# Mixture of experts behind attention: two rows per token gathered onto a residual on chip in place of additive scatters to the output

## What was changed

The tiles are ordered by rank and then by expert: first the tiles with rows 0 to 511 of each of the eight experts, then those with rows 512 to 1023, and so on. A tile's scaled rows (now scaled by ACT in four activations) are stored by one plain DMA to `rows_out`, an HBM array with the same slots as `rows_in`. The residual stays on chip in `xres`; for each block of 512 tokens GpSimd waits for as many stored tiles as the block needs, gathers the first and then the second row of each token with additive indirect DMAs (four each), and copies the block to the output. `rows_out` (71,680 rows of 128 floats) is cleared by 28 stores during attention. The token ids are gone from the rows; weights and biases of an expert are loaded by one DMA; the row buffers are a ring of six; the tile table is worked out with matmuls over 128 entries; all loops are written out.

```diff
 NBUF = 3
+N_GROUPS = N_TILES // NBUF
+REGION = CAP // TS
+DUMP = E * REGION
+OUT_ROWS = (DUMP + 4) * TS
+N_CLEAR = 28
+CLEAR = OUT_ROWS // P * D // N_CLEAR
+N_YROW = 6
...
+    rows_out = nc.dram_tensor("rows_out", (OUT_ROWS, D), F32, kind="Internal").ap()
+        xres = sb("xres", [P, NB * SUB, D])
...
@@ SyncE @@
+            def clear(n):
+                sp.dma_start(pieces[:, n * CLEAR:(n + 1) * CLEAR].rearrange("p (n w) -> p n w", w=TSUB * D),
+                             zeros.unsqueeze(1).to_broadcast([P, CLEAR // (TSUB * D), TSUB * D])).then_inc(s["clear_in"], 16)
+            for n in range(N_CLEAR):
+                clear(n)
+                if n % 4 == 3 and n // 4 + 2 < E:
+                    load_expert(n // 4 + 2)
...
+            def store_rows(t):
+                r = sp.value_load(tout[0:1, t:t + 1], min_val=0, max_val=DUMP * TS + (NBUF - 1) * TS)
+                after(sp, "yo_ready", t + 1)
+                sp.dma_start(rows_out[bass.ds(r, TS), :].rearrange("(p j) w -> p j w", p=P), yo[t % NBUF][:]
+                             ).then_inc(s[f"stored{t % NBUF}"], 16)
+            for t in range(N_TILES + NBUF):
+                if real(t + 1):
+                    load_rows(t + 1)
+                if real(t) and t > 0:
                     load_weights(t)
+                if real(t - NBUF):
+                    store_rows(t - NBUF)
...
@@ ScalarE @@
+            def weigh(t):
+                after(act, "wv_ready", t + 1)
+                after(act, f"stored{t % NBUF}", t // NBUF * 16, alone=True)
+                after(act, "yo_tr", t + 1)
+                for j in range(TSUB):
+                    last = nc.scalar.activation(yo[t % NBUF][:, j, :], TY[:, j * D:(j + 1) * D], ACT.Copy,
+                                                scale=wv[t % NBUF][:, j:j + 1])
+                last.then_inc(s["yo_ready"], 1)
...
+                    if c == 0 and real(t - 2):
+                        weigh(t - 2)
...
@@ GpSimd @@
-                after(pool, "yo_ready", t.no + 1, alone=True)
-                for j in range(TSUB):
                     nc.gpsimd.indirect_dma_start(
-                        out, bass.IndirectOffsetOnAxis(ap=tok[t.buf][:, j:j + 1], axis=0),
-                        yo[t.buf][:, j, :], None, compute_op=ALU.add).then_inc(s[f"summed{t.buf}"], 16)
+            def tiles_stored(b):
+                stored = pool.value_load(need_u[b:b + 1, 0:1], min_val=16, max_val=N_GROUPS * 16)
+                for k in range(NBUF):
+                    pool.wait_ge(s[f"stored{k}"], stored)
+                    pool.nop(nofuse=True)
+            def gather(b, k):
+                for j in range(SUB):
+                    nc.gpsimd.indirect_dma_start(
+                        xres[:, b * SUB + j, :], None, rows_out,
+                        bass.IndirectOffsetOnAxis(ap=slots[:, b, k, j:j + 1], axis=0),
+                        compute_op=ALU.add).then_inc(s[f"got{k}_{b % 2}"], 16)
+            def second(b):
+                after(pool, f"got0_{b % 2}", fills(b, 2) * (SUB * 16), alone=True)
+                gather(b, 1)
+            def leave(b):
+                after(pool, f"got1_{b % 2}", fills(b, 2) * (SUB * 16), alone=True)
+                nc.gpsimd.dma_start(batch(ov, b), batch(xres, b)).then_inc(s["out_in"], 16)
+            for b in range(NB - 1):
+                tiles_stored(b)
+                gather(b, 0)
+                if b > 0:
+                    second(b - 1)
+                if b > 1:
+                    leave(b - 2)
...
@@ VectorE @@
-            def weigh(t):
-                after(dve, "wv_ready", t.no + 1)
-                after(dve, f"summed{t.buf}", (t.fills - 1) * (TSUB * 16))
-                nc.vector.tensor_copy(tok[t.buf][:], tok_f[t.buf][:])
-                after(dve, "yo_tr", t.no + 1)
-                nc.vector.tensor_tensor(yo[t.buf][:], TY[:].rearrange("p (j d) -> p j d", j=TSUB),
-                                        wv[t.buf][:].unsqueeze(2).to_broadcast([P, TSUB, D]), ALU.mult).then_inc(s["yo_ready"], 1)
```

More of the change, by code:

```diff
@@ L81, in part @@
             return whole[:, at:at + widths[name]]
+        xres = sb("xres", [P, NB * SUB, D])
+        wres = sb("wres", [P, E, WBLOCK], F32R)
+        first_sb = sb("first_sb", [P, sum(FIRST.values())])
+        table_sb = sb("table_sb", [P, sum(TABLE.values())])
         wproj = part(first_sb, FIRST, "w_proj").rearrange("p (n d) -> p n d", n=N_PROJ)
         idn = part(first_sb, FIRST, "ident")
[L85 to L100, removed]
+        entry_e = part(table_sb, TABLE, "entry_e")
+        entry_from = part(table_sb, TABLE, "entry_from")
+        entry_val = part(table_sb, TABLE, "entry_val")
+        tile_no = part(table_sb, TABLE, "tile_no")
+        group_no = part(table_sb, TABLE, "group_no")
+        dump_row = part(table_sb, TABLE, "dump_row")
         bef16 = sb("bef16", [P, P], BF16)
@@ L137, in build @@
         msum = sb("msum", [P, E])
-        macc = sb("macc", [P, E])
-        macc16 = sb("macc16", [P, E], BF16)
+        cum16 = sb("cum16", [P, NB, E], BF16)
         rk = sb("rk", [P, SUB, E])
         slot_f = sb("slot_f", [P, TOP_K, SUB])
-        slots = [sb(f"slots{i}", [P, TOP_K, SUB], U32) for i in range(2)]
-        cnt = sb("cnt", [1, E])
+        slots = sb("slots", [P, NB, TOP_K, SUB], U32)
+        cum_sel = sb("cum_sel", [P, NB, E])
+        cum = sb("cum", [P, NB])
         fill_at = sb("fill_at", [1, E], U32)
[L147 to L153, removed]
+        val16 = sb("val16", [P, 2], BF16)
+        valid = sb("valid", [P, 1])
+        valid16 = sb("valid16", [P, 1], BF16)
+        pos = sb("pos", [P, 1])
+        pos1 = sb("pos1", [P, 1])
+        pick16 = sb("pick16", [P, N_TILES], BF16)
+        until = sb("until", [P, NB])
         trow_f = sb("trow_f", [1, N_TILES])
-        texp_f = sb("texp_f", [1, N_TILES])
+        tdump = sb("tdump", [1, N_TILES])
         trow = sb("trow", [1, N_TILES], U32)
+        tout = sb("tout", [1, N_TILES], U32)
         texp = sb("texp", [1, N_TILES], U32)
[L158 to L161, removed]
+        need = sb("need", [NB, 1])
+        need_g = sb("need_g", [NB, N_GROUPS])
+        need_s = sb("need_s", [NB, 1])
+        need_u = sb("need_u", [NB, 1], U32)
         attention = ExitStack()
@@ L167, in sa @@
             return attention.enter_context(nc.sbuf_tensor(name, shape, dt))
+        second_sb = sa("second_sb", [P, sum(SECOND.values())])
+        lrows = part(second_sb, SECOND, "lepe_rows").rearrange("p (t d) -> p t d", t=TAPS)
+        cosT = part(second_sb, SECOND, "cos_t")
+        sinT = part(second_sb, SECOND, "sin_t")
+        hmask = part(second_sb, SECOND, "head_mask")
+        wo = part(second_sb, SECOND, "w_o")
+        lb = part(second_sb, SECOND, "lepe_b")
+        gateT = part(second_sb, SECOND, "gate_t")
+        rankw = part(second_sb, SECOND, "rank_w").rearrange("p (j e) -> p j e", j=SUB)
+        reg0 = part(second_sb, SECOND, "region").rearrange("p (j e) -> p j e", j=SUB)
+        bef = part(second_sb, SECOND, "before")
+        wproj_h = sa("wproj_h", [P, N_PROJ, D], F32R)
+        wproj_l = sa("wproj_l", [P, N_PROJ, D], F32R)
+        wconv = sa("wconv", [P, TAPS, D])
+        wconv_h = sa("wconv_h", [P, TAPS, D], F32R)
+        wconv_l = sa("wconv_l", [P, TAPS, D], F32R)
         wraw = [sa(f"wraw{i}", [P, WPACK]) for i in range(2)]
-        xin = [sa(f"xin{i}", [P, SUB, D]) for i in range(2)]
-        xre = [sa(f"xre{i}", [P, SUB, D]) for i in range(2)]
         xn = sa("xn", [P, SUB, D])
@@ L249, in hbank, with on @@
         def hbank(t, c):
-            return HB[(t.buf * FC + c) % len(HB)]
+            return HB[(t * FC + c) % len(HB)]
+        def on(i, lag):
+            return 0 <= i - lag < NB
         def has_ln(i):
             return on(i, -2) or on(i, 2)
[L256 to L264, removed]
@@ L294, in build, with real, fills @@
-        xv = x.rearrange("(b j p) d -> p (b j) d", p=P, j=SUB)
[L295 to L301, removed]
+        def all_of(n):
+            return min(n, NB)
+        def real(t):
+            return 0 <= t < N_TILES
+        def fills(n, ring):
+            return n // ring + 1
@@ new lines, in x_arrived, with rows_of, rows_free, batch @@
+        def x_arrived(eng, b):
+            for g, (lo, hi) in enumerate(X_GROUPS):
+                if lo == b:
+                    after(eng, f"x_in{g}", 16, alone=True)
+        def rows_of(b):
+            return yrow[b % N_YROW]
+        def rows_free(eng, b):
+            after(eng, f"scat{b % N_YROW}", b // N_YROW * (SUB * TOP_K * 16), alone=True)
+        xv = x.rearrange("(b j p) d -> p (b j) d", p=P, j=SUB)
+        ov = out.rearrange("(b j p) d -> p (b j) d", p=P, j=SUB)
+        def batch(v, b, n=1):
+            return v[:, b * SUB:(b + n) * SUB, :]
@@ L385, in _ @@
-            tile_pipeline(sp, load_tile, 0)
+                r = sp.value_load(trow[0:1, t:t + 1], min_val=0, max_val=DUMP * TS)
+                after(sp, "x_tr", t - NBUF + 1)
```

(221 more changed lines are left out.)

309 lines of the change are left out of this document (109 added, 200 removed).

## The program it belongs to

```python
x = x + attn(layernorm(x), ...)              # x: (16, 512, 128)
h = layernorm(x)
gate_probs = softmax(h @ gate_w.T)           # 8 experts
top_v, top_i = top_k(gate_probs, 2)
comb_w = einsum('bsk,bske->bse', top_v, one_hot(top_i, 8))
out = zeros_like(h)
for e in range(8):
    z = silu(h @ w1[e] + b1[e])              # 128 -> 512
    y = z @ w2[e] + b2[e]                    # 512 -> 128
    out = out + y * comb_w[..., e:e + 1]
return x + out
```

## Where the time went without the edit

| what | value |
|---|---|
| time, median of 3 runs (lowest to highest) | 712.98 us (707.61 to 713.4) |
| time of the profiled execution, and its span | 713.53 us, 711.7 us |
| busy PE, DVE, ACT, POOL | 556.8, 482.9, 260.4, 454.5 us |
| mean granted clock of TensorE | 0.871 |
| moved by DMA | 93.65 MB |

### Profiler output for the unedited kernel

The page is one execution under the profiler, slowest core; times in us unless marked ns, Lnnn a source line. Parts: engine busy times, 40 slices in busy tenths (PEclk is TensorE's granted clock), DMA queues, the critical chain, the costliest instruction groups (busy, mean ns, idle before and its releaser), DMA issues. The chain is left out here.

```text
span 711.7 us, 11849 instructions
## 1 busy us (share of the span) xinstructions
PE 556.8 (78%) x2977; PEld 445.1 (63%) x2977; DVE 482.9 (68%) x1523; ACT 260.4 (37%) x502; POOL 454.5 (64%) x346
## 2 busy tenths in 40 slices
PE   3999999999899999740199969869696969888700
PEld 3778777877777777530088747658584757666500
DVE  6676777788777888655079958758585858676600
ACT  3434333233332332130055535435364445445200
POOL 3341566567666777767016678787886877886865
PEclk9999899899999999755589989989899889999755
DMA  7324222122222222113658869777788777876322
GB/s 267 105 89 134 65 78 77 60 73 85 72 83 70 73 66 62 56 55 103 229 201 237 237 123 245 192 174 191 183 218 204 168 195 183 195 183 147 35 26 26
DMA packets 72483, 93.65 MB, mean 132 GB/s; under 512 B 12673, under 2 KB 57729, under 8 KB 67330
## 3 DMA queue, kind: packets, MB, share of 16 engines
q1 hardware_dynamic: 45890, 74.05, 31.5%
q0 software_dynamic: 26560, 19.22, 18.7%
HBM read 25.90 MB, written 26.18 MB: 73 GB/s over the span
## 5 line engine op out<-in xcount | busy, mean ns | idle before, releaser
L726 POOL DMA_INDIRECT out_x<-yo,tok x156 | 252.1, 1616 | 116.7 <-DVE yo L1026 57.0
L677 POOL DMA_INDIRECT rows_in<-yrow,slots x128 | 124.5, 973 | 56.9 <-issue 33.5
L1039 DVE TENSOR_TENSOR hl<-hf,hh 128x512 fp32r<-128x512 f32 x156 | 108.1, 693 | 5.4
L647 ACT ACTIVATE hf<-qp,bst 128x512 f32<-128x512 f32 x104 | 71.6, 688 | 104.9 <-PE qp L401 86.8
L1037 DVE CAST hh<-hf 128x512 fp32r<-128x512 f32 x156 | 69.8, 448 | 15.6 <-ACT hf L647 14.5
L1024 DVE CAST tok<-tok_f 128x4 uint32<-128x4 f32 x39 | 7.8, 199 | 70.3 <-DMA out_x<-yo,tok 70.2
L699 POOL TENSOR_TENSOR rs<-ve,half 128x8 f32<-128x8 f32 x20 | 36.2, 1810 | 25.4 <-DVE ve L775 24.4
L647 ACT ACTIVATE hf<-kvp,bst 128x512 f32<-128x512 f32 x52 | 35.8, 688 | 45.4 <-PE kvp L401 39.7
L399 PE MATMUL qp<-xT_h,wst 128*128 128x512 f32 x104 | 47.5, 457 | 1.5 <-DVE xT_l L1005 1.5
L582 ACT ACTIVATE yrow<-x,nb,rs 128x128 f32<-128x128 f32 x64 | 26.4, 483 | 51.6 <-DVE nb L901 45.5
L394 PE MATMUL rows<-first_sb,xg 128*128 128x128 f32 x156 | 24.3, 280 | 25.7 <-DMA xg<-rows_in 25.7
(11 more groups left out here) (175 smaller groups left out, 1516.6 us busy)
## 6 DMA issues: line engine op xcount, KB each, us to landing
wst<-wres SPq DMA_DIRECT2D x39, 1024.0 KB
xg<-rows_in SPq DMA_DIRECT2D x39, 274.0 KB
xin<-in_x SPq DMA_DIRECT2D x16, 256.0 KB
wraw<-in_w_experts SPq DMA_DIRECT2D x8, 512.0 KB, 4.8
xre<-in_x SPq DMA_DIRECT2D x16, 256.0 KB
out_x<-x SPq DMA_DIRECT2D x16, 256.0 KB
out_x<-yo,tok POOLq DMA_INDIRECT x156
rows_in<-tail SPq DMA_DIRECT2D x9, 274.0 KB, 3.6
```

The lines of the kernel that those rows point to most:

```text
L647: nc.scalar.activation(hf[c][:], hbank(t, c)[:], ACT.Silu, bias=bst[t.buf][:, c:c + 1]).then_inc(s["h_silu"], 1)
L677: nc.gpsimd.indirect_dma_start(rows_in, bass.IndirectOffsetOnAxis(ap=slots[o][:, k, j:j + 1], axis=0), rows_of(f, o)[:, j, :], None).then_ ...
L726: nc.gpsimd.indirect_dma_start(out, bass.IndirectOffsetOnAxis(ap=tok[t.buf][:, j:j + 1], axis=0), yo[t.buf][:, j, :], None, compute_op=ALU ...
L1039: nc.vector.tensor_tensor(hl[c][:], hf[c][:], hh[c][:].bitcast(F32), ALU.subtract).then_inc(s["h_low"], 1)
```

## Forecast, written ahead of the run

GpSimd's additive row scatters were taken to bound the tiles before, its gathers the end after: first gather at 430 us, plus 237 us of gathers, 16 us of copies and some 5 us of last chain, 688 us; range 655 to 722 us.

## Measured

Slower: a run takes 3.2% more time than it did.

The changed kernel takes 735.55 us (median of 10 runs, 731.53 to 737.75); the kernel before takes 712.34 us (10 runs, 707.61 to 715.97). The ratio is 1.0324, 95% interval 1.029 to 1.0358: 3.2% slower. The profiled execution has a span of 733.5 us against 711.7.

The account below looks back on a forecast made before the run.

Parts of the forecast that it names:

- attention was taken as even: In attention: dropped loop bounds and x2 stores against 36.7 MB of clearing stores queued ahead of expert loads, taken as even.
- strongest way to slower: Clears stall attention some 15 us, gathers take 2.1 us each: 445 + 269 + 21 = 735 us; slower had chance 0.20.
- The tiles: Expert tiles: freed of scatters, scaling moved from DVE to ACT; 6.8 us a tile, 39 tiles ending near 617 us.
- The end on GpSimd: After nine stored tiles: gathers from 430 us, 128 taking 237 us, copies 16 us, last chain some 5 us: 688 us.

## Afterwards

### Why the prediction was wrong

The forecast was 688 us, 3.5% faster; measured were 735.55 us, 3.2% slower.

- **The step that failed: attention was taken as even, with the clearing stores beside it.** This is the main cause of the measured slowdown. 36.7 MB of clears were put ahead of the expert loads in SyncE's queue, four before each load. A load landed 12.9 us after its issue instead of 4.8, the loads were issued 12 to 16 us apart, and ACT stood 40.7 us waiting for them, in the middle of attention steps. The last expert weights were converted at 113 us instead of 68, and the first tile began 30 us later. With only the order of loads and clears changed, so that the loads come first, the same kernel took 688.14 us where the kernel before took 704.36 (ratio 0.978, against 1.032 with the loads behind the clears); by the two ratios the order costs some 39 us, an estimate (1.0324 less 0.9777, times 712 us). With the clears left in place and the loads issued on ScalarE's queue, it took 689.94 us at the same 401 GB/s, so the queue's order is the cause, and not the bandwidth that the clears take.
- **The forecast's strongest way to slower named this mechanism**: clears that stall attention, by some 15 us, without saying where the 15 us come from. The diff alone gave the order, and the landing time of a load with 5 MB ahead of it follows from a bandwidth: at the 402 GB/s measured here, 5.2 MB are 13 us for each of six loads. That its sum, 735 us, is the measured time is luck: it put the first gather at 445 us, 11 us too early, a gather at 2.1 us where 1.94 were measured, which is 21 us too much for 128, and the rest at 21 us where it was 29.
- **Attention without the stall was not even but shorter.** Where no load stands behind clears, the last batch's expert counts are there at 320.0 to 323.0 us in three profiles (loads on ScalarE's queue; loads first and gathers that don't add; loads first and one row gathered), against 327.0 us in the kernel before. From there to the first tile it takes 17.7 to 17.9 us (17.6 in the changed kernel itself) where the kernel before takes 25.5, and the eight stores to `rows_in` between them are issued in 9.0 to 9.5 us instead of 16.8. So the first tile starts at 337.7 to 340.9 us instead of 352.5, some 12 to 15 us earlier. (The kernel that differs only in the order has 331.7 us, in a profile with a higher granted clock: 0.98 from 20 to 120 us against 0.91 to 0.93 in the three.) The chips' times for the kernel before differ by 1%, so up to some 4 us of the difference may be the chip's. In the changed kernel this gain hides part of a stall of some 40 us, and 30 us of late start are left. Which of the changes in attention (loops written out, x kept on chip, the narrower rows) gave it isn't shown.
- **The tiles: right, a little quicker than said.** The forecast was 6.8 us a tile, 265 us for all 39; they took 260 us from the first transpose to the last matmul (322 us in the kernel before), and in the middle 6.4 us a tile against 7.4. ACT was forecast at 5.9 us a tile, from 4.0 us of its old work (the rows of the kernel before give 3.8 to 3.9) and four scalings of 0.48 us; a scaling took 0.37 us and ACT 4.9 us a tile, while the PE is full. What of the gain is the scaling's move to ACT and what the missing scatters isn't shown; the kernel before had 6.3 us a tile before its scatters filled their buffers.
- **The end on GpSimd: right in mechanism.** The forecast let the first gather start some 78 us behind the first tile and 128 gathers and 16 copies run for 258 us from there. Measured were 74 us (456.3 less 382.5) and 277 us: a gather takes 1.64 us and 0.3 us of issue, not 1.85 in all, which makes 11 us (the forecast took the 1.55 us of the last 12 scatters, where the mean of all was 1.62); copies between them and waits make the rest. With the second row of each token left out, 64 gathers instead of 128, and the loads ahead of the clears, 619.54 us remain, against 688.14 with both rows, so the gathers and not the tiles set the end.
- **The sum.** 688 + 30 for the late start - 4 + 19 gives the span of 733 us. From the first tile to the end the change gains only 8 us (359.2 to 351.0), because the work taken out of the tiles comes back behind them; the 30 us lost before them outweigh that.

### What to carry to other kernels

A bulk transfer that nobody waits for soon cost nothing to be seen here once no load that is waited for stood behind it in its queue, and some 39 us while six did: look at what is issued after it, and price that load by the bytes ahead of it. Taking slow indirect DMAs off the pace of a pipeline gains only what doesn't come back after it: work out when the first of them can start, and add up their issue times from there. When two parts of a change move the time in opposite directions, time each by itself before judging the change.

### What the runs showed of the hardware

- An additive indirect DMA of 128 rows of 512 bytes takes GpSimd 1.55 to 1.64 us whether it scatters to HBM or gathers into SBUF; without the addition a gather takes 0.96 us, like a plain scatter (0.97).
- With many stores ahead, issuing itself is held up: SyncE took mostly 9 to 12 us for four clears (0.47 us for the quickest single one) and 3.1 us for one load (median), where a load's issue took 0.34 us in the kernel before.
- A transfer on another engine's queue passes such a backlog: 7.3 us to landing beside 401 GB/s of stores, against 12.9 us in the same queue. The Trainium skill, "DMA: Bandwidth & Descriptors", section "Issuing engines are not separate DMA queues", says that starting DMAs from several engines saves only the time to initiate them; here the median landing fell by 5.6 us as well, and the measurement decides.
- Plain gathers, cheaper on GpSimd, slowed the tiles beside them from 6.4 to 10.3 us (496 matmuls in 160 us), in the one run that has them, for a reason that stays open.
